# New engine orders in a fused attention and GRU kernel, and hT_hi written by ACT

## The edit

POOL no longer writes hT_hi: ACT does, in `hT_hi_half`. POOL now does rstd1 at the start of a body, and z times h of the last step before the next batch's hT_lo. ACT computes h_nat (`h_tiles`) in two halves at two places, and hnb of half 1 before the tanh of half 0 in the last step. DVE does norm1 before the first g_lo, dots earlier, the statistics of the second half (`norm2`) behind the first n_input, and new_h of half 0 before the second n_input. PE interleaves the two halves of the next batch's first sum with the transposes at the end of a body. The whole change, with context lines cut:

```diff
                 pool.wait_ge(mv_done, b + 1)
                 if b > 0:
-                    pool.wait_ge(h_done, b)
+                    pool.wait_ge(h_done, b * 2)
                 rstd_of(rstd[:], shift[:], mv, T, b + 1, vare_done, pow_done, rstd_done)
...
                 n = b * QS + 2 * l + c + 1
                 h = h0T if l == 0 else hkT
-                if l == 0:
-                    pool.wait_ge(h0T_done, b * 2 + c + 1)
-                else:
-                    pool.wait_ge(hk_done, n - 2)
-                pool.tensor_scalar(hT_hi[:, cols(c)], h[:, cols(c)], 1.0, 0.0, ALU.mult, ALU.add
-                                   ).then_inc(hT_hi_done, 1)
                 pool.wait_ge(hT_hi_done, n)
                 pool.tensor_tensor(hT_lo[:, cols(c)], h[:, cols(c)], hT_hi[:, cols(c)], ALU.subtract
...
                 rstd1(1)
                 rstd2_half(0, 0)
+                rstd2_half(0, 1)
                 split_h(0, 0, 0)
-                rstd2_half(0, 1)
                 split_h(0, 0, 1)
             def body(b, par, attend, prepare):
+                if prepare:
+                    rstd1(b + 2)
                 for l in range(L - 1):
                     z_times_h(b, l, 0)
...
                     split_h(b, l + 1, 0)
                     split_h(b, l + 1, 1)
-                    if prepare and l == 0:
-                        rstd1(b + 2)
                 if attend:
                     rstd2_half(b + 1, 0)
-                    split_h(b + 1, 0, 0)
                 z_times_h(b, L - 1, 0)
                 if attend:
...
                 z_times_h(b, L - 1, 1)
                 if attend:
+                    split_h(b + 1, 0, 0)
                     split_h(b + 1, 0, 1)
...
         @block.scalar
         def _(act):
-            def h_tiles(b, par):
+            def h_tiles(b, par, c):
                 act.wait_ge(rstd_done, b + 1)
                 if b > 1:
                     act.wait_ge(agg_ps, b * 2 - 2)
-                for t in range(T):
+                for t in range(c * TH, (c + 1) * TH):
                     last = act.activation(h_nat[par][:, t, :], x_nat[par][:, t, :], ACT.Relu, bias=shift[:, t:t + 1],
                                           scale=rstd[:, t:t + 1])
...
                                ACT.Copy).then_inc(hi_done, 1)
+            def hT_hi_half(b, l, c):
+                n = b * QS + 2 * l + c + 1
+                if l == 0:
+                    act.wait_ge(h0T_done, b * 2 + c + 1)
+                    if b > 0:
+                        act.wait_ge(in_ps, n - 2)
+                else:
+                    act.wait_ge(hk_done, n - 2)
+                act.activation(hT_hi[:, cols(c)], (h0T if l == 0 else hkT)[:, cols(c)], ACT.Copy).then_inc(hT_hi_done, 1)
             def first():
-                h_tiles(0, 0)
+                h_tiles(0, 0, 0)
+                h_tiles(0, 0, 1)
                 row_of_ej(0, 0)
                 leaky_tile(0, 0, 0, True)
...
                     exp_tile(0, t)
                     if t == 2:
-                        h_tiles(1, 1)
+                        h_tiles(1, 1, 0)
+                        h_tiles(1, 1, 1)
                     if t == TH + 2:
                         aggT_half(0, 0, 0, True)
...
                 leaky_tile(1, 1, 1)
                 h0T_half(0, 0, 1)
+                hT_hi_half(0, 0, 0)
+                hT_hi_half(0, 0, 1)
                 act.wait_ge(setup_dve, 12)
...
                 z_gate(b, 0, 1)
                 hi_half(b, 0, 0)
+                hT_hi_half(b, 1, 0)
                 n_gate(b, 0, 1)
                 if attend:
...
                 hi_half(b, 0, 1)
+                hT_hi_half(b, 1, 1)
                 if attend:
                     leaky_tile(a, a_par, 4)
+                if prepare:
+                    h_tiles(b + 2, par, 0)
+                if attend:
                     exp_tile(a, 3)
                 g_hi_half(b, 1, 0)
...
                 if attend:
                     leaky_tile(a, a_par, 6)
+                if prepare:
+                    h_tiles(b + 2, par, 1)
+                if attend:
                     exp_tile(a, 6)
-                if prepare:
-                    h_tiles(b + 2, par)
-                if attend:
                     aggT_half(a, a_par, 0)
                 hnb_half(b, 1, 1)
...
                     probT_tile(a, a_par, 4)
                     hi_half(b, 1, 0)
+                    hT_hi_half(b, 2, 0)
                 r_gate(b, 1, 1)
                 z_gate(b, 1, 1)
                 if not attend:
                     hi_half(b, 1, 0)
+                    hT_hi_half(b, 2, 0)
                 n_gate(b, 1, 1)
                 if attend:
...
                 hi_half(b, 1, 1)
+                hT_hi_half(b, 2, 1)
                 if attend:
                     probT_tile(a, a_par, 5)
...
                 r_gate(b, 2, 0)
                 z_gate(b, 2, 0)
+                hnb_half(b, 2, 1)
                 n_gate(b, 2, 0)
-                hnb_half(b, 2, 1)
                 r_gate(b, 2, 1)
                 z_gate(b, 2, 1)
...
                 if attend:
                     h0T_half(a, a_par, 1)
+                    hT_hi_half(a, 0, 0)
+                    hT_hi_half(a, 0, 1)
                 if prepare:
                     leaky_tile(b + 2, par, 1)
...
             def dots(b, par):
-                dve.wait_ge(h_done, b + 1)
+                dve.wait_ge(h_done, b * 2 + 2)
                 if b == 0:
                     dve.wait_ge(setup_dve, 6)
...
             def x1_half(b, par, c):
+                x1_sum(b, par, c)
+                norm2(b, par, c)
+            def x1_sum(b, par, c):
                 n = b * 2 + c + 1
...
                 dve.scalar_tensor_tensor(x1[par][:, ts, :], att[:], -1.0, x1[par][:, ts, :], ALU.max,
                                          ALU.add).then_inc(x1_done, 1)
+            def norm2(b, par, c):
+                n = b * 2 + c + 1
                 dve.wait_ge(x1_done, n)
                 for t in range(TH):
...
                     away_tile(a, a_par, 1)
                     scores(a, 1)
+                if prepare:
+                    norm1(b + 2, par)
                 g_lo_half(b, 0, 0)
                 g_lo_half(b, 0, 1)
...
                     away_tile(a, a_par, 4)
                     edge_tile(a, a_par, 4)
-                if prepare:
-                    norm1(b + 2, par)
-                if attend:
                     scores(a, 4)
                 g_lo_half(b, 1, 0)
...
                     edge_tile(a, a_par, 6)
                     scores(a, 6)
+                if prepare:
+                    dots(b + 2, par)
                 if attend:
                     lo_half(b, 1, 0)
...
                 if attend:
                     att_half(a, a_par, 0)
-                if prepare:
-                    dots(b + 2, par)
                 g_lo_half(b, 2, 0)
                 if attend:
...
                     split_h0(a, 0)
                     att_half(a, a_par, 1)
-                    x1_half(a, a_par, 1)
+                    x1_sum(a, a_par, 1)
                 n_input(b, 2, 0)
                 if attend:
+                    norm2(a, a_par, 1)
+                    new_h(b, 2, 0)
                     n_input(b, 2, 1)
-                    new_h(b, 2, 0)
                 else:
                     new_h(b, 2, 0)
...
                 gates_h(b, 2, 1)
                 gates_g(b, 2, 1)
-                if attend and not prepare:
-                    begin(a, a_par)
                 h_back(b, 2, 0)
                 if attend:
+                    neighbours(a, a_par, 0, 0, 0)
+                h_back(b, 2, 1)
+                if attend:
                     h0T_half(a, a_par, 1)
-                h_back(b, 2, 1)
-                if prepare:
-                    begin(a, a_par)
+                    neighbours(a, a_par, 0, 0, 1)
             run(pe, first, body)
...
```

## The program it belongs to

```python
def reference(x, adj, W, a, weight, w_ih, w_hh, b_ih, b_hh):   # x (8, 1024, 128), adj (8, 1024, 1024) int32
    h = jnp.maximum(_layernorm(x, axis=-1), 0.0)
    x = x + _L0_gnn_ref(h, adj, W, a)                  # attention
    h = jnp.maximum(_layernorm(x, axis=-1), 0.0)
    return x + _L1_gnn_ref(h, adj, weight, w_ih, w_hh, b_ih, b_hh)

def _L0_gnn_ref(h, adj, W, a):
    Wh = jnp.matmul(h, W)
    e = (Wh @ a1)[:, :, None] + (Wh @ a2)[:, None, :]  # a1, a2: the halves of a
    e = jnp.where(e > 0, e, 0.2 * e)
    e = jnp.where(adj > 0, e, -9e15)
    return jax.nn.elu(jnp.matmul(_softmax(e, axis=2), Wh))

def _L1_gnn_ref(x, adj, weight, w_ih, w_hh, b_ih, b_hh):
    A = (adj != 0).astype(x.dtype)
    h = x
    for i in range(3):
        m = jnp.einsum('bnd,de->bne', h, weight[i])
        aggr = jnp.einsum('bst,bsd->btd', A, m)
        h = _gru_cell(aggr, h, w_ih, w_hh, b_ih, b_hh) # r, z sigmoids, n = tanh(i_n + r*h_n); (1-z)*n + z*h
    return h
```

## Where the time went without the edit

| | before |
|---|---|
| time, median of 3 runs | 742.43 us (742.2 to 743.38) |
| profiled execution: own time, span | 743.05 us, 741.2 us |
| PE busy | 644.1 us (87%) |
| DVE busy | 533.8 us (72%) |
| ACT busy | 451.0 us (61%) |
| POOL busy | 288.5 us (39%) |
| chain of waits that ended last | PE 51%, DVE 21%, ACT 14%, POOL 7%, issue 6% |
| one middle batch, 334 to 423 us | 89.00 us; PE busy 79.31, DVE 66.54, ACT 56.12, POOL 37.00, granted clock 0.96 |

### One profiled run, no edit

How to read it: one execution, slowest core, us unless ns; L and a number is a source line. 1 busy time by engine, 2 the same in 40 slices (tenths; PEclk the granted TensorE clock), 3 DMA queues, 4 the chain that set the end, 5 groups by cost and what they waited for, 6 DMA issues and landing times.

```text
span 741.2 us, 8817 instructions
## 1 busy us (share of the span) xinstructions
PE 644.1 (87%) x2845; PEld 474.4 (64%) x2845; DVE 533.8 (72%) x1218; ACT 451.0 (61%) x777; POOL 288.5 (39%) x295
## 2 busy tenths in 40 slices
PE   3587998979898998979889799897998979998996
PEld 2475756667575774658656586665756667666775
DVE  5768975669675795867947878567886679666444
ACT  2874866467774668556675576654857467754443
POOL 1104533335345153542623526325444335145442
PEclk9698999989999899999999899998999989999998
DMA  6421330113201231013310132012230113000101
GB/s 230 146 86 57 88 111 1 59 57 113 86 1 58 86 114 57 21 37 109 94 53 29 51 121 86 28 58 57 85 99 16 58 29 114 1 0 1 30 1 28
DMA packets 28670, 47.40 MB, mean 64 GB/s; under 512 B 1672, under 2 KB 19408, under 8 KB 28624
## 3 DMA queue, kind: packets, MB, share of 16 engines
q1 hardware_dynamic: 28624, 46.84, 19.9%
HBM read 42.60 MB, written 4.23 MB: 63 GB/s over the span
## 4 chain that ended last, share of the span: by engine, by line
PE 51%; DVE 21%; ACT 14%; POOL 7%; issue 6%; DMA 0%; DVEq 0%; POOLq 0%; ACTq 0%
PE ps_g L953 15%; PE ps_x L915 8%; PE ps_x L896 7%; ACT h_nat L350 3%; DVE hkT L724 3%; DVE nn L721 3%; DVE away L638 2%; ACT score L386 2%; DVE score L654 2%; PE ps_hn L896 2%; PE ps_x L936 2%; PE ps_r L963 2%; PE ps_r L964 2%; PE ps_r L962 2%; POOL zh L297 2%
## 5 line engine op out<-in xcount | busy, mean ns | idle before, releaser
L953 PE MATMUL ps_g<-edges,h_hi 128*128 128x512 f32 x384 | 163.1, 425 | 8.4 <-DVE h_lo L730 6.6
L953 PE MATMUL ps_g<-edges,h_lo 128*128 128x512 f32 x384 | 156.9, 409 | 0.0
L295 POOL TENSOR_SCALAR tz<-tz 128x512 f32<-128x512 f32 x48 | 29.7, 618 | 224.8 <-ACT tz L427 224.8
L386 ACT ACTIVATE score<-score,nmax 128x1024 f32<-128x1024 f32 x64 | 73.6, 1151 | 71.4 <-DVE nmax L654 71.3
L915 PE MATMUL ps_x<-probT,h_nat 128*128 128x512 f32 x224 | 99.4, 597 | 2.4 <-ACT probT L393 2.4
L953 PEld LDWEIGHTS ps_g<-edges,h_hi 128*128 128x128 f32 x384 | 77.1, 201 | 28.5 <-DVE h_lo L730 10.2
L896 PE MATMUL ps_x<-ident,score 128*128 128x128 f32 x512 | 72.6, 282 | 26.1 <-ACT aggT L401 15.1
L654 DVE CUSTOM_DVE_ANT_0 score<-score,away 128x1024 f32<-128x1024 f32 x64 | 89.2, 1394 | 7.8 <-ACT score L380 6.8
L896 PEld LDWEIGHTS ps_x<-ident,score 128*128 128x128 f32 x512 | 59.7, 145 | 42.4 <-ACT aggT L401 16.6
L953 PEld LDWEIGHTS ps_g<-edges,h_lo 128*128 128x128 f32 x384 | 76.7, 200 | 15.2
L393 ACT ACTIVATE probT<-ps_x 128x512 f32<-128x512 f32 x128 | 70.9, 596 | 13.3 <-PE ps_x L896 13.2
(11 more groups left out here) (133 smaller groups left out, 1331.6 us busy)
## 6 DMA issues: line engine op xcount, KB each, us to landing
adj_in<-in_adj SPq DMA_DIRECT2D x64, 512.0 KB, 3.3
x_nat<-in_x SPq DMA_DIRECT2D x8, 512.0 KB, 4.3
ej<-ej_kept_at SPq DMA_DIRECT2D x8, 512.0 KB, 3.6
out<-nn SPq DMA_DIRECT2D x16, 256.0 KB, 2.3
probT<-in_L_gnn_weight SPq DMA_DIRECT2D x1, 192.0 KB
probT<-in_L_gnn_w_ih SPq DMA_DIRECT2D x1, 192.0 KB
probT<-in_L_gnn_w_hh SPq DMA_DIRECT2D x1, 192.0 KB
ej_kept_at<-ej_row SPq DMA_DIRECT2D x8, 4.0 KB
```

The lines of the kernel that those rows point to most:

```text
L386: act.activation(score[t % U][:], score[t % U][:], ACT.Exp, bias=nmax[:, t:t + 1], scale=-1.0, accum_out=rowsum[:, t:t + 1]).then_inc(exp_ ...
L953: last = pe.matmul(ps_g[c][:], part[:, s, :], edges[par][:, s, cols(c)], start=(s == 0 and part is h_hi), stop=(s == T - 1 and part is h_lo))
```

## Timing with the edit

Faster: a run takes 3.1% less time than it did.

The changed kernel takes 719.54 us, median of 4 runs (717.49 to 720.08), beside 742.32 us before: a ratio of 0.9693, 95% interval 0.9661 to 0.9724, 22.8 us less.

A forecast was written before the change was run, and what follows sets the result against it. PE's own work plus the places where PE stops was taken to bound the kernel. Savings less new waits made net 5 us times six, 30 us, and 1 us elsewhere: 711 us, 8 times in 10 between 699 and 728.

The forecast's parts named there:

- the end of the batch: At the seam between batches, hkT of half 0 ready about 4 us sooner: 2.5 us of stop and 2 of clock saved.
- the h_nat tiles: Before aggT, where PE waits up to 2.5 us six times: tiles split in two fall into ACT's idle time, 2 us.
- new waits: norm1 before g_lo, rstd1 before the first z times h, hT_hi ahead of a tanh on ACT: about 1.5 us lost per batch.
- The low clock behind a stop: After PE's stop between batches, matmuls run slowly for some 6 us: of about 3 us lost, 2 come back.
- The way to a slower time: At a batch's start norm1 holds g_lo, rstd1 holds z times h; PE stops 6 us, about 750 us; slower 0.08.

## Review

### Why the prediction held in sum and not in its parts

The prediction was 711 us, between 699 and 728, as the net of three terms: 4.5 us per batch from the end of the batch, 2 us from the h_nat tiles, and 1.5 us of new waits against them. The time came out at 719.54 us; the direction and the range held, but the first two terms were given to the wrong parts, and the third was about right in size, but came from only one of the three places named.

**The main cause is the early place of the h_nat tiles, with the rstd1, norm1 and dots that go with it.** With it alone added to the kernel before, the kernel takes 711.43 us, 31.0 us less (ratio 0.9586, interval 0.9565 to 0.9607); taken out of the changed kernel, it costs 26.6 us. In the kernel before, eight tiles of h_nat (3.17 us) stood between exp and aggT on ACT, PE stood 2.5 us for aggT, and norm1 stood on DVE ahead of a score and of g_lo, for which PE waited 0.7 us. Moved into idle time of ACT, the tiles release PE at once, and no other wait took the place: PE's waits in a batch fell from 9.6 to 5.9 us with this part alone. The prediction counted the aggT wait (2 us), which is the right mechanism, and saw no more in the part than that; a middle batch became 5.2 us shorter with it. What it missed are the waits for g_lo and probT, 1.1 us, and the clock: with this part alone the granted clock in the 7 us behind the end of a batch is 0.72 in the mean of five ends, against 0.56 before, though the stop there is 4.7 us in both. The clock is read from one execution of each, and over the whole span the executions of both kernels lie in the same range (0.953 to 0.968 before, 0.953 to 0.967 with this part), so its share is less certain than that of the stops. With the h_nat tiles alone put back into the changed kernel it took 737.76 us: 18.2 us of the 26.6 us.

**The step that failed is the first term: the end of a batch as the larger of the two gains.** The prediction took half 0 of hkT to be ready 4 us sooner, PE to have eight matmuls to do before half 1, and 1 to 2.5 us of stop to remain; 2.5 us of stop and 2 us of clock were to be saved per batch. Half 0 does come early (PE waits 0.40 us for it), but half 1 still has to pass POOL's rstd2, four tiles of h0 on ACT, the tanh and two DVE instructions, and PE stops 3.06 us for it. The stop saved is 4.66 - 0.40 - 3.06 = 1.2 us. With the orders at the end of a batch put back on all four engines, hT_hi still on ACT, the kernel takes 725.39 us: they are worth 5.9 us in all, not 4.5 times six. Against the kernel with the early tiles alone (711.43 us) the kernel that has the new end of a batch as well, with hT_hi on POOL, takes 708.20 us; the two were timed in different comparisons, and their intervals touch (0.9565 to 0.9607, and 0.9539 to 0.9574), so a gain of 2 to 3 us there is likely and not certain. In the traces of these two, five middle batches gain 4.7 us and the last two lose 2.0: the prediction read seven stops of 4.66 us in the kernel before, but the seventh is 1.0 us, as the last end had another order, and there the new order lengthens the stop.

**The new waits were about right in size, and came from one of three places.** The prediction looked for 1.5 us per batch in norm1 and rstd1 at the start of a batch and in hT_hi ahead of a tanh. The first two show almost nothing: a wait for g_lo of 1.6 us in the first batch and one of 1.5 us in the third. hT_hi on ACT is the cost. With POOL writing it again and all orders kept, the kernel takes 708.20 us, 11.3 us less than the changed one. In the changed kernel PE stops 0.77 us for hkT of half 1 in the first step, where ACT's 0.62 us of hT_hi stand ahead of that half's tanh, and 0.96 us in the second; with hT_hi on POOL neither stop is there, and the wait for exp falls from 0.7 to 0.2 us. In the second step ACT's hT_hi, ahead of the r gate, explains 0.4 us of it. The other 0.6 us the prediction did not look for: POOL, rid of hT_hi, starts hT_lo earlier, DVE's hkT runs beside it and takes 1.66 us, and with hT_hi on POOL 0.98 us; this is read from the overlap and not tested alone. POOL had the time: hT_hi and hT_lo are needed only behind a neighbour sum. It was busy 37 of the 89 us of a batch before.

So the sum runs: 31.0 us from the early tiles and what goes with them, some 3 us from the new end of a batch, 11.3 us given back by hT_hi on ACT, 22.8 us in all. The prediction had 12, 27 and 9 us for these. That the total lies within the range is luck: 24 us too much for the end of a batch and 19 us too little for the tiles nearly cancel.

**The low clock behind a stop** was forecast to give 2 us per batch back, by the new end of a batch. The whole change gave 1.4 (3.1 us lost in 7 us before, 1.7 after), and the early tiles alone, with the stop as long as before, 1.1. The Trainium skill, page "TensorE: Matmul & The Clock Gate", section "HAM oscillation — how this bites in real kernels", says that repeated idle gaps of PE put its clock back to the lower level, so that each piece of work starts slow. The trace of the kernel before agrees: behind the stop of 4.66 us the matmuls take 0.63 us instead of 0.40, and the granted clock is 0.52 to 0.59 at all five ends read.

**The way to a slower time** that the prediction named, norm1 and rstd1 at the start of a batch stopping PE, did not come about: that part alone made the kernel 4% faster.

### What to carry to other kernels

Where an engine's in-order stream has a long block of work for later in front of something that the bottleneck waits for, and idles just before that block, move the block into the idle time; the input of the block has to move with it on the other engines. An engine with little busy time is not thereby the one to relieve: an instruction taken from it must not land in front of a chain on a busier one, and it is the neighbours in the new stream that set its price, as does what the relieved engine then does earlier. Look at the first and the last pass of a loop by themselves: the last end of a batch had a better order before. When several reorderings go in together, time each alone: here one part alone gave 31.0 us, more than the whole, and another cost 11.3 us.

### What the runs showed of the hardware that was not expected

The same stop was followed by different stretches of low clock. With the early tiles alone PE stops 4.7 us at each of the first six ends of a batch, and the clock in the 7 us behind it is by turns 0.80, 0.63, 0.78, 0.61 (1.00 is 2.4 GHz, 0.50 is 1.2 GHz). In the changed kernel stops of 3.1 us were followed by a mean of 1.00 once, 0.76 three times and 0.51 once. And a stop of 2.52 us for aggT left the next four transposes at 0.66 us in the kernel before, and at 1.12 us with the tiles put back into the changed kernel. What decides it these runs don't show; a single batch tells little of what a stop costs.

DVE's subtraction that forms hkT took 1.64 us at the end of a batch before, while POOL formed z times h, and 0.69 us in the changed kernel, where POOL's z times h had ended before it began. In the second step of a batch it took 1.66 us in the changed kernel, while POOL formed hT_lo, and 0.98 us with hT_hi on POOL.
